# Cross attention: output projection in two halves, and three reorderings at the start, in slot 10 and at the end

**Profiler page.** One profiled execution on the slowest core, in us unless ns is written; L12 is line 12 of the kernel. 1 busy time (PEld: TensorE's weight loads), 2 busy tenths in 40 slices (PEclk: granted clock), 3 DMA queues, 4 the chain that ended last, 5 costly groups with the idle time before them and its releaser, 6 DMA issues.

```text
span 1494.0 us, 66033 instructions
## 1 busy us (share of the span) xinstructions
PE 1391.2 (93%) x29984; PEld 999.7 (67%) x29984; DVE 1077.5 (72%) x3356; ACT 754.0 (50%) x623; POOL 1245.7 (83%) x435
## 2 busy tenths in 40 slices
PE   6989999999999999999999999999999999999985
PEld 4336667676766767676776767676776767667674
DVE  5557777777777777777777777777777777777720
ACT  2125555555554555555555555555555455455553
POOL 1008998989998898899999898998989899889996
PEclk9999999999999999999999999999999999999998
DMA  9204554545545444544554455554545455444420
GB/s 293 78 24 149 162 163 147 171 142 178 167 155 161 147 158 134 185 158 157 163 161 161 141 161 175 163 170 149 165 150 166 138 177 165 150 158 157 139 73 8
DMA packets 39161, 224.90 MB, mean 151 GB/s; under 512 B 4546, under 2 KB 4578, under 8 KB 26882
## 3 DMA queue, kind: packets, MB, share of 16 engines
q1 hardware_dynamic: 38882, 220.68, 45.3%
HBM read 216.90 MB, written 3.77 MB: 148 GB/s over the span
## 4 chain that ended last, share of the span: by engine, by line
PE 64%; DVE 22%; ACT 7%; issue 5%; POOL 1%; DMA 1%; SPq 0%; ACTq 0%; POOLq 0%; DVEq 0%
PE ps L234 17%; DVE masked L323 17%; PE ps L274 16%; PE ps L289 12%; ACT probs L358 7%; PE ps L251 5%; PE ps L303 5%; PE ps L266 5%; DVE den_inv L347 3%; PE ps L650 3%; PE ps L242 1%; ACT sums L609 1%; DVE tile_max L323 1%; DMA probs<-in_x 1%; POOL sums L410 1%
## 5 line engine op out<-in xcount | busy, mean ns | idle before, releaser
L323 DVE CUSTOM_DVE_ANT_0 masked<-ps,mask_tile 112x500 bf16<-112x500 f32 x1536 | 980.9, 671 | 315.7 <-PE ps L234 298.6
L358 ACT ACTIVATE probs<-ps,mask_bias 125x1792 f32<-125x1792 f32 x384 | 673.9, 1755 | 612.3 <-PE ps L274 581.5
L410 POOL TENSOR_TENSOR sums<-sums,probs 125x1792 f32<-125x1792 f32 x192 | 766.8, 3994 | 13.6 <-ACT probs L358 3.9
L410 POOL TENSOR_TENSOR sums<-probs 125x1792 f32<-125x1792 f32 x96 | 383.5, 3995 | 211.3 <-ACT probs L358 211.2
L234 PE MATMUL ps<-kT,qdb 32*112 32x500 bf16 x1536 | 478.4, 411 | 39.1 <-DVE tile_max L323 35.4
L274 PE MATMUL ps<-qd,kT 32*125 32x112 f32 x12288 | 434.2, 270 | 8.4 <-issue 8.4
L274 PEld LDWEIGHTS ps<-qd,kT 32*125 32x125 f32 x12288 | 434.4, 185 | 8.6 <-issue 7.3
L289 PE MATMUL ps<-probs,v 125*32 125x112 f32 x12288 | 374.2, 261 | 5.0 <-issue 4.3
L289 PEld LDWEIGHTS ps<-probs,v 125*32 125x32 f32 x12288 | 303.3, 110 | 75.4 <-issue 51.5
L234 PEld LDWEIGHTS ps<-kT,qdb 32*112 32x112 bf16 x1536 | 161.4, 123 | 224.5 <-DVE tile_max L323 159.7
L266 PE MATMUL ps<-max_rows,ones_row 4*125 4x448 bf16 x1536 | 188.3, 391 | 17.5 <-ACT probs L358 14.7
(11 more groups left out here) (45 smaller groups left out, 243.3 us busy)
## 6 DMA issues: line engine op xcount, KB each, us to landing
kT<-in_kt SPq DMA_DIRECT2D x96, 1000.0 KB, 8.0
v<-in_ctx SPq DMA_DIRECT2D x96, 1000.0 KB
mask_tile<-mask_add SPq DMA_DIRECT2D x32, 328.1 KB, 15.8
x_res<-in_x SPq DMA_DIRECT2D x16, 224.0 KB, 16.2
out<-result SPq DMA_DIRECT2D x16, 224.0 KB, 16.0
probs<-in_x SPq DMA_DIRECT2D x14, 224.0 KB, 9.2
v<-in_wq_t SPq DMA_DIRECT2D x1, 1024.0 KB, 5.8
woutT<-in_wout_t SPq DMA_DIRECT2D x1, 1024.0 KB, 20.8
```

What stands on the lines that cost most here:

```text
L323: nc.vector.tensor_tensor_reduce(out=masked[0:PAIR_Q, t % 2, :], in0=bank[0:PAIR_Q, 0:KEYS], in1=mask_tile[0:PAIR_Q, b % 2, KEYS * c:KEYS ...
L358: nc.scalar.activation(probs[0:LANES, k % PROBS], ps[0:LANES, 0:TILES_R, 0:BANK_Q], ACT.Exp, bias=mask_bias[0:LANES, n:n + 1], scale=SCALE ...
L410: nc.gpsimd.tensor_tensor(total, before, probs[0:LANES, slot % PROBS], ALU.add).then_inc(summed, 1)
```

**Old kernel.**

| what | value |
|---|---|
| median of 3 runs (range) | 1494.43 us (1491.52 to 1504.87) |
| the profiled execution's own time | 1495.71 us |
| its span in the profile | 1494.0 us |
| PE busy | 93% |
| POOL busy | 83% |
| DVE busy | 72% |
| ACT busy | 50% |
| granted clock, mean | 0.987 |
| chain of waits: PE, DVE, ACT | 64%, 22%, 7% |

**Task.**

```python
x = layernorm(hidden) * gamma + beta
Q = split_heads(x @ Wq.T)                  # K, V = split_heads(ctx)
scores = einsum('bhsd,bhtd->bhst', Q, K) * scale
probs = softmax(where(mask, scores, -inf))
attn = einsum('bhst,bhtd->bhsd', probs, V)
out = hidden + attn.reshape(B, S, 512) @ Wout.T
```

**Modification.** The output projection of two batches is cut into two parts of 256 columns (even batch slot 8, odd batch slot 0) instead of four of 128 (slots 8, 9, 0, 1). The load of x's second unit is issued ahead of the first keys. In the fill plan the transposes of unit u+1 come before the last projection chunk of unit u. The turning matmul of slot 10 comes before the values matmuls. The last addition of POOL is left out, and PE sums the denominators from both the partial sums and the last probs.

```diff
-OUT_PARTS = 4
+OUT_PARTS = 2
 OUT_COLS = HIDDEN // OUT_PARTS
-OUT_AT = [(0, 8), (0, 9), (1, 0), (1, 1)]
+OUT_AT = [(0, 8), (1, 0)]
...
+        def last_denominators(pe):
+
+            pe.wait_ge(summed, ADDS * BATCH - 1)
+            for source in (sums[0:LANES, (SUMS * BATCH - 1) % 2], probs[0:LANES, (SLOTS - 1) % PROBS]):
+                for e in range(2):
+                    for r in range(TILES_R):
+                        own_q = source[:, r, :].rearrange("p (g e q) -> p g e q", g=BLOCKS, e=2)[:, :, e, :]
+                        mm = nc.tensor.matmul(den[ROW * r:ROW * (r + 1), :, :], ones[0:LANES, e, :], own_q,
+                                              start=False, stop=True, skip_group_check=True,
+                                              tile_position=(0, ROW * r))
+            mm.then_inc(den_done, 1)
...
+            load_x(1)
             load_k(sp, 0, 0)
-            for u in range(1, UNITS):
+            for u in range(2, UNITS):
                 load_x(u)
...
                 for a in range(ADDS):
-                    add_slot(pool, b, a)
+                    if (b, a) != (end, ADDS - 1):
+                        add_slot(pool, b, a)
...
+                    if k == ROWS_SLOT and b < end:
+                        turn_rows(pe, b + 1)
                     if k > 0:
                         times_values(pe, b, k - 1)
                     elif b > 0:
                         times_values(pe, b - 1, SLOTS - 1)
                     if tiles:
                         score_tile(pe, tiles[3])
-                    if k == ROWS_SLOT and b < end:
-                        turn_rows(pe, b + 1)
...
             times_values(pe, end, SLOTS - 1)
-            for e in range(2):
-                add_denominators(pe, end, SUMS - 1, e)
+            last_denominators(pe)
...
-FILL_PLAN = [(kind, u, c) for u in range(UNITS) for kind in ("x", "q") for c in range(BLOCKS)]
+FILL_PLAN = [(kind, 0, c) for kind in ("x", "q") for c in range(BLOCKS)] + [("x", 1, c) for c in range(BLOCKS)]
+for _u in range(1, UNITS):
+    FILL_PLAN += [("q", _u, c) for c in range(BLOCKS - 1)]
+    FILL_PLAN += [("x", _u + 1, c) for c in range(BLOCKS)] if _u + 1 < UNITS else []
+    FILL_PLAN += [("q", _u, BLOCKS - 1)]
```

**Estimate beforehand.** The prediction took PE (93% busy) and the single score banks, which make scores and exponentials alternate, to bound a steady slot. It summed 1494.4 - 8 (start) - 5 (tail) - 1 (turning matmul) = 1480.4 us, forecast 1480, range 1471 to 1490.

**After the run.** The edit hardly moved the run time (-0.46%).

The changed kernel takes 1490.03 us (median of 13 runs, 1487.47 to 1493.15) against 1496.81 us (13 runs, 1490.75 to 1504.87) for the kernel before: ratio 0.9954, 95% interval 0.9938 to 0.9970. That is 6.8 us faster, half of the 14 us forecast, and 0.03 us outside the range. The profiled execution took 1493.15 us, with a span of 1491.4 us.

What follows compares the result with a forecast made beforehand.

Steps and rivals of the forecast that it cites:

- The start: forecast -8 us: Before the batches: reordered transposes save 5.4 us and the earlier x load 2.5 us.
- The term for units 3 and 4: In the start: copies of normalised rows go under the last projection chunk, so 5.4 us goes.
- units 3 and 4 each stall PE for the four copies, 2.58 us: In the start: PE stands still for 2.58 us of normalised-row copies and some issue, in each of two units.
- The term for x's second unit: In the start: loaded ahead of 1 MB of keys, its waiting chain starts about 3 us earlier, bringing 2.5 us.
- 2.5 us should reach the end: In the start: of the about 3 us by which x's chain begins earlier, 2.5 us shorten the kernel.
- The tail: forecast -5 us: At the end: the last GpSimd addition (4.0 us) leaves the front of the denominators, for which PE waited 4.79 us.
- The turning matmul: forecast -1 us: In slot 10 of the batches: turning the maxima earlier gains 1 us.
- PE is the limit in slot 10: Reason given in the batches for crediting the earlier turn of the maxima with only 1 us.
- The halves: forecast nothing, give or take 4 us: In the batches: savings of wider projection parts are offset by unfilled slack in plain slots, over some 30 slot pairs.
- 2.9 + 1.9 + 3.24 against 2 x 4.02: In the batches: other PE work, a half and a plain slot, 8.05 us, against two slots with quarters, 8.04 us.
- all from the two ends: Whole kernel: the gain from 1494.4 to 1480.4 us comes from start and tail.

**Why the prediction was half right.**

The accounts of the seven kernels, in us against the kernel before. Ends are start plus tail from the traces, batches the difference of an undisturbed even plus odd batch times 15.5, measured the ratio's difference from 1 times 1496; the rest is what is left over, for stops and clock above all.

| kernel | ends | batches | measured | rest |
|---|---|---|---|---|
| changed | -9.6 | +9.5 | -6.9 | -6.8 |
| changed, projection in quarters | -10.7 | +4.5 | -2.1 | +4.1 |
| before, halves alone | -0.2 | +5.0 | +0.3 | -4.5 |
| changed, turning matmul in its old place | -9.6 | +5.0 | -9.1 | -4.5 |
| changed, two quarters in slots 8 and 0 | -8.0 | +9.9 | +5.5 | +3.6 |
| changed, turning matmul in its old place, 72 instructions added ahead of the batches | -6.6 | +5.0 | +1.2 | +2.8 |
| changed, turning matmul in its old place, 192 instructions added ahead of the batches | -2.0 | +5.0 | +11.2 | +8.2 |

The ratios' intervals are some 2 to 3 us to each side, and the start differs by up to 2.5 us between traces of kernels that share its code, so a rest is good to some 3 or 4 us.

**The main cause.** The change gained 9.6 us at its two ends, as the two traces show. It lost about as much, an estimated 9.5 us, in the batches, by two costs that add up in undisturbed pairs (84.54 us before, 85.15 after): 0.32 us for the halves, 0.29 us for the earlier turning matmul. Each of the two was switched alone and measured. So ends and batches cancel, and the 6.8 us that the kernel is faster are in size what PE's stops for instructions, which became shorter, and the clock behind them gave back. The mean granted clock was 0.992 over the changed kernel's 13 runs and 0.985 over 34 runs of the kernel before. Over those 34 runs 0.01 of mean clock goes with 10.6 us, so the difference is worth 7.6 us, an estimate by correlation. The prediction had -8 - 5 - 1 = -14 us, with neither the cost in the batches nor the stops.

**The start: forecast -8 us, measured -5.3.** Both terms came short. The term for units 3 and 4 was 5.4 us: it took the whole 2.58 us in which ACT copies the four chunks of a unit, twice, as time that PE stands still. But the copies begin beside PE's own transposes, and PE was idle only 1.60 us in each unit. Moving the transposes ahead brought some 3.7 us: from unit 2's first projection matmul to the last copy of the start it took 103.88 - 36.09 = 67.8 us before and 98.91 - 34.77 = 64.1 after. The step that failed is "units 3 and 4 each stall PE for the four copies, 2.58 us": the length of an entry of the chain was taken for the wait.

The term for x's second unit, loaded ahead of the first keys, was 2.5 us, and 1.3 came. DVE's statistics began 2.9 us sooner (at 10.99 instead of 13.87 us). But the normalising of three tiles took 3.16 us instead of 1.46, with POOL's query spreads running beside it, the transposes behind it began 1.0 us sooner (17.73 instead of 18.77), and unit 2's first projection matmul 1.3 us sooner (34.77 instead of 36.09). Here the step that failed was "2.5 us should reach the end": the chain was followed from the transfer for one link and not to the next stage. The last 0.3 us came between the last copy and the first exponential. The share of each link was read from the two traces and not tried.

**The tail: forecast -5 us, measured -4.3.** The step was right. The wait ahead of the denominators fell from 4.79 to 0.75 us as the last GpSimd addition left, and twice as many matmuls there took 1.72 us from start to end, as the half had before.

**The turning matmul: forecast -1 us, measured +3 to +4.5.** The step "PE is the limit in slot 10" failed, not in slot 10 but behind it. With the matmul back in its old place and the rest of the change kept, the kernel took 1486.84 us instead of 1490.03 (the intervals of the two ratios overlap), and the undisturbed pair was 0.29 us shorter, which settles it. Moved ahead, the matmul made slot 10 itself 0.21 us shorter, in both batches of a pair, but three kinds of later slots longer, slot 0 of an odd batch by 0.32 us. In its old place it stood between two score tiles and gave DVE time to empty a ring bank; moved away, the tiles are back to back and a later one waits 0.18 us for DVE. The prediction looked at which engine was busy in one slot, not at what the matmul separated.

**The halves: forecast nothing, give or take 4 us; measured +5 in undisturbed batches.** The size of a half was right (1.91 us against 1.9), and the slot left without a projection did fall to its 3.24 us loop. What was off are the other terms of "2.9 + 1.9 + 3.24 against 2 x 4.02" (which comes to 8.04, not 8.05; and 4.02 - 1.06 is 2.96, not 2.9). With the halves as the only change, the slot with a half takes 5.32 us in an even batch and 5.00 in an odd one, not 4.8; the first of the two slots with a quarter had taken 4.46 and 4.15 us, not 4.02. These two errors nearly cancel, to +0.14 us over the four slots of a pair. The other 0.18 us of the +0.32 come in slots further on (4 and 10), which the sum left out. Two quarters in the halves' slots cost the same (85.18 us a pair against 85.15), so the place costs, and the width is worth nothing.

**What no step had: where PE runs out of instructions.** Before, PE stopped seven times in the scores, up to 1.6 us, behind transfers that filled the DMA engines, and three times the granted clock then fell to 0.5 for some microseconds. A batch with such a fall was 3.0 to 3.4 us longer than an undisturbed one; a batch with a stop behind which the clock held was 0.3 to 1.2 us longer, with the stop in the scores or in the values matmuls alike. In the changed kernel all 15 stops of the batches lie in the values matmuls, none over 0.93 us, and their batches were 0.5 to 1.2 us longer (all from the third batch on). So the place itself was not seen to make a stop cheaper; the stops there are shorter, and in these traces the clock fell behind none of them.

The kernels with quarters have stops in the scores and a rest of 0 to +4 us; those with halves and nothing added have them in the values matmuls, but for one of 0.2 us, and a rest of -4.5 to -6.8. That this is not the work of the halves themselves is shown by the run that added 72 instructions once ahead of unchanged batches: the stops moved into the scores, undisturbed pairs kept their 84.86 us, and the ratio rose from 0.9939 (0.9920 to 0.9959) to 1.0008 (0.9986 to 1.0030), 7 us more than the 3.2 us by which the first exponential came later. In time this stands on the medians of 12 runs each and on their mean clock, 0.982 against 0.992; the one execution traced was the fastest, and its batches were no longer. The step of the prediction that failed here is "all from the two ends": it took the rest of the kernel's time as fixed.

The Trainium skill, "Runtime: NRT & Kernel Launch", section "Instruction fetch mechanics", says that an engine's instructions are streamed in blocks of 16 KiB (256 instructions) by a DMA queue of its own, and that this is mostly hidden. The trace agrees on the size (3.87 MB in 236 packets). Most of the packets have no stop behind them here either, but 14 in the kernel before do. Each stop ends 1.2 to 1.6 us after a packet has landed, and in the run with 72 added instructions the longest took 2.3 us.

What stays open: why a stop is longer where it lies in the scores. That the halves move the stops through their smaller number of instructions a pair was seen in the traces only (66033 instructions in the kernel before, 65425 with halves alone). No run kept the halves and restored the count. Whether added instructions act by the place in the stream or by the later start was not parted. And why 192 of them put the stops into the scores, not out of them, is not known.

**What to carry to other kernels.**

- Cut a periodic kernel into undisturbed periods, ends and the rest before judging a change: undisturbed periods here repeat to some 0.02 us, while whole runs of one kernel spread by 10 us and more, and a cost of 5 us in the periods can vanish in them.
- An entry of the chain of waits is not the wait of the engine behind it: the copies lasted 2.58 us there, and PE stood idle 1.60 us. Read the idle time in the timeline before pricing its removal.
- When the instruction stream is long and transfers come in bursts, look for waits on "issue" in the middle of a group of matmuls, and for the clock behind them. Instructions added once ahead of the loop move them; an experiment on something else moves them too, and its time then tells of both.
- Before moving an instruction, ask what it stood between. One that separates two uses of a ring can be worth more there than its own time. And look at the slots behind: here the slot it left gained 0.21 us, and later ones lost more.

**What was not expected of the hardware.**

- Behind all 15 stops of PE for instructions of 1.5 to 2.3 us in the batches of the eight traces, the granted clock fell to 0.5: with quarters kept in the changed kernel it was 0.50 over 712 to 716 us, behind the stop of 1.85 us. For shorter ones the rows show both. Behind 1.41 us in the kernel before (at 1034.38) and 0.86 us in the changed one (at 526.08) it stayed at 1.00; with 192 instructions added it fell to 0.50 behind 1.15 us (at 795.01). And the changed kernel has one fall behind no such stop at all, but behind a wait of PE for DVE of 0.59 us; that batch was 2.8 us longer than an undisturbed one.

```profile
267.63 0.42 PE L234 MATMUL ps<-kT,qdb 32*112 32x500 bf16 x1 [0.59 <-DVE tile_max L335]
```

```profile
270.00:272.00 2.00, 2.00 (x38) 1.59 (x34) 0.32 (x1) 0.53 (x3) 1.92 (x2) 0.50 0.30 119
```

- Over 34 runs of the kernel before, the mean granted clock ran from 0.976 to 0.990, and the lower it was, the longer the run (1489 to 1505 us, correlation -0.92).
- DVE's normalising of three tiles took 3.16 us in the changed kernel and 1.46 us before. The timelines, after and then before, show POOL's spreads beside the first and none beside the second.

```profile
14.42 3.16 DVE L572 TENSOR_SCALAR probs<-probs,mean_var,rstd 112x512 f32<-112x512 f32 x3
15.12 1.11 POOL L397 TENSOR_TENSOR qd<-qT,own_head 128x448 f32<-128x448 f32 x1
16.19 1.11 POOL L397 TENSOR_TENSOR qdb<-qT,own_head 128x448 bf16<-128x448 f32 x1
```

```profile
15.73 0.93 POOL L385 TENSOR_TENSOR qdb<-qT,own_head 128x448 bf16<-128x448 f32 x1
...
17.17 1.46 DVE L558 TENSOR_SCALAR probs<-probs,mean_var,rstd 112x512 f32<-112x512 f32 x3
```

The Trainium skill, "SBUF — State Buffer", section "Who interferes with whom", says that DVE and GpSimd share one pair of ports as an exclusive lock and that a tensor_scalar can be an operation that takes it; the doubled time agrees, and POOL's spreads also grew, from 0.93 to 1.11 us. That this lock is the cause is argued, not shown: no run took POOL's work away from there.
